# An LSTM layer: the sums of Wx's blocks move to GpSimd, and the seven-product pairs begin at step 22

### What does this kernel compute?

```python
xz = jnp.einsum('ntd,dk->ntk', x, Wx) + b
def step(carry, xz_t):
    prev_h, prev_c = carry
    z = xz_t + prev_h @ Wh
    ai, af, ao, ag = jnp.split(z, 4, axis=1)
    i, f, o, g = sigmoid(ai), sigmoid(af), sigmoid(ao), tanh(ag)
    next_c = f * prev_c + i * g
    next_h = o * jnp.tanh(next_c)
    return (next_h, next_c), next_h
return x + hs          # hs: all next_h
```

### What was edited?

TS goes from 28 to 22 and NA, the first step with the second pair of scales, from 24 to 22. TensorE does x units up to a fixed list of sums per step. The eight sums go from VectorE (steps 6 to 11, 14, 15) to GpSimd, in one row behind step 2's h product. The first four high parts go from ScalarE to VectorE (steps 9 and 10), the other four to ScalarE's steps 11 to 14. VectorE's low parts, scales and bias work come earlier: t_rest in steps 11 to 18, common_scales in 12, pair_bias in 13, pair_bias_change in 18. ScalarE makes the means of x in steps 5 to 10, three of them in step 5.

```diff
-    TS = 28
+    TS = 22
-    NA = 24
+    NA = 22
-    NXA = NA // XM
+    NXA = 3
-    LAG = 8
+
+    X_DUE = [XU * (t + AHEAD + 1) for t in range(N32)]
+    X_DUE += [X_DUE[-1] + 101 * (t - N32 + 1) // 10 for t in range(N32, TS - 4)]
+    X_DUE += [X_DUE[-1] + 7, XU * TS]
...
-                    for i in range(XU if t < LAG else XU - 1 if t < TS - 4 else XU // 3):
-                        if done < XU * min(TS, t + AHEAD + 1):
-                            x_part(done // XU, done // XU % U, done % XU, 1)
-                            done += 1
+                    while t < TS - 2 and done < X_DUE[t]:
+                        x_part(done // XU, done // XU % U, done % XU, 1)
+                        done += 1
...
-                if 5 <= t < 12:
-                    for n in range(NXA + 2 * (t - 5), min(NXA + 2 * (t - 4), NX)):
+                if 5 <= t < 11:
+                    for n in range(NXA if t == 5 else NXA + 2 * t - 9, NXA + 2 * t - 7):
                         x_mean(n)
-                if 15 <= t < 23:
-                    i, piece = (t - 15) % 4, (t - 15) // 4
+                elif 11 <= t < 15:
                     act.wait_ge(t_summed, 8)
-                    t_half(i, piece)
+                    t_half(t - 11, 1)
...
+            def t_half(i):
+
+                dve.wait_ge(t_summed, 4)
+                nc.vector.tensor_scalar(t_hi[i][:, 0:TW // 2].rearrange("p (j c) -> p j c", j=NS),
+                                        wx_block(*((0, 1), (0, 0), (1, 1), (1, 0))[i], 0), w_scale[0], None,
+                                        ALU.mult).then_inc(t_hi_first, 1)
...
-                elif 6 <= t < 12:
-                    t_sum(t - 6)
+                elif 9 <= t < 11:
+                    t_half(2 * t - 18)
+                    t_half(2 * t - 17)
+                elif 11 <= t < 19:
+                    t_rest(t - 11)
+                if t == 11:
+                    x_most(1)
                 elif t == 12:
-                    x_most(1)
+                    common_scales(1)
                 elif t == 13:
-                    common_scales(1)
-                elif 14 <= t < 16:
-                    t_sum(t - 8)
-                elif 16 <= t < 24:
-                    t_rest(t - 16)
-                if t == 15:
                     pair_bias()
-                elif t == 19:
+                elif t == 18:
                     pair_bias_change()
...
         @block.gpsimd
         def _(pool):
+            def t_sum(n):
...
+                if n > 0:
+                    pool.wait_ge(t_summed, n)
+                nc.gpsimd.tensor_tensor(wx_block(*a, piece), wx_block(*a, piece), wx_block(*b, piece),
+                                        op).then_inc(t_summed, 1)
+
             for i in range(4):
+                if i == 3:
+
+                    pool.wait_ge(w_lo_ready[0], NP)
+                    pool.wait_ge(z_done, 3)
+                    for n in range(8):
+                        t_sum(n)
```

More of the change, by code:

```diff
@@ L129, in lstm_residual_kernel @@
         t_summed = sem("t_summed")
-        t_hi_ready = sem("t_hi_ready")
+        t_hi_first = sem("t_hi_first")
+        t_hi_rest = sem("t_hi_rest")
         t_lo_ready = sem("t_lo_ready")
@@ L455, in t_half @@
                 nc.scalar.activation(t_hi[i][:, s].rearrange("p (j c) -> p j c", j=NS), src, ACT.Copy,
-                                     scale=w_scale[0]).then_inc(t_hi_ready, 1)
+                                     scale=w_scale[0]).then_inc(t_hi_rest, 1)
             def x_mean(n):
@@ L531, in _ @@
                         seed_pair(t % U)
+                    if k + 2 == 0:
+                        act.wait_ge(scales_ready, 2)
+                        act.wait_ge(t_lo_ready, 4)
                     if k + 2 >= 0:
@@ L700, in t_rest @@
                 src = wx_block(*((0, 1), (0, 0), (1, 1), (1, 0))[i], piece)
-                dve.wait_ge(t_hi_ready, n + 1)
+                if piece == 0:
+                    dve.wait_ge(t_hi_first, i + 1)
+                else:
+                    dve.wait_ge(t_hi_rest, i + 1)
                 nc.vector.scalar_tensor_tensor(out=t_lo[i][:, s].rearrange("p (j c) -> p j c", j=NS), in0=src,
@@ L852, in _ @@
         def _(pool):
-            for i in range(4):
+            def t_sum(n):
+                piece, i = n // 4, n % 4
+                if i == 0:
+                    a, b, op = (1, 1), (0, 1), ALU.subtract
+                elif i == 1:
+                    a, b, op = (0, 1), (0, 0), ALU.subtract
+                elif i == 2:
+                    a, b, op = (0, 0), (1, 1), ALU.add
+                else:
+                    a, b, op = (1, 0), (0, 0), ALU.subtract
+                if n > 0:
+                    pool.wait_ge(t_summed, n)
+                nc.gpsimd.tensor_tensor(wx_block(*a, piece), wx_block(*a, piece), wx_block(*b, piece),
+                                        op).then_inc(t_summed, 1)
+            for i in range(4):
+                if i == 3:
[3 more added lines that the diff above has]
+                        t_sum(n)
                 pool.wait_ge(most_ready, i + 1)
```

### What did one profiled run look like?

One profiled execution on the slowest core, in us unless ns is written; L12 is line 12 of the kernel. 1 busy time (PEld: TensorE's weight loads), 2 busy tenths in 40 slices (PEclk: granted clock), 3 DMA queues, 4 the chain that ended last, 5 costly groups with the idle time before them and its releaser, 6 DMA issues.

```text
span 672.0 us, 38500 instructions
## 1 busy us (share of the span) xinstructions
PE 654.9 (97%) x15736; PEld 425.7 (63%) x15736; DVE 521.3 (78%) x2449; ACT 416.0 (62%) x1464; POOL 1.9 (0%) x8
## 2 busy tenths in 40 slices
PE   7989999999999999999999999999999999999994
PEld 2323444444667777776777777777777767777762
DVE  3977787788787878778787878878787877878764
ACT  2575895775666666566666656666665656666552
POOL 0000000000000000000000000000000000000000
PEclk9999999999999999999999999999999999999999
DMA  8970000000000000000000000000000000000000
GB/s 326 414 290 10 18 10 19 18 12 18 20 12 20 16 16 8 16 16 11 12 16 16 8 16 16 15 8 16 16 8 16 16 16 8 16 16 8 18 19 17
DMA packets 13154, 26.20 MB, mean 39 GB/s; under 512 B 1456, under 2 KB 9904, under 8 KB 12080
## 3 DMA queue, kind: packets, MB, share of 16 engines
q1 hardware_dynamic: 13104, 25.50, 10.1%
HBM read 17.10 MB, written 8.39 MB: 38 GB/s over the span
## 4 chain that ended last, share of the span: by engine, by line
PE 87%; DVE 8%; DMA 2%; ACT 2%; issue 1%; SPq 0%; POOL 0%; ACTq 0%; DVEq 0%
PE z L224 53%; PE z L266 33%; DMA wx<-in_wx 2%; DVE wx_lo L589 1%; DVE c L633 1%; DVE wx_hi L769 1%; DVE wh_lo L589 1%; ACT wh_hi L498 1%; DVE ig L627 1%; DVE c L622 1%; ACT ifo L391 0%; DVE wx_magn L762 0%; DVE cT L638 0%; DVE oT L652 0%; ACT z L405 0%
## 5 line engine op out<-in xcount | busy, mean ns | idle before, releaser
L391 ACT ACTIVATE ifo<-z 128x128 f32<-128x128 f32 x256 | 71.8, 281 | 189.3 <-PE z L224 186.9
L266 PE MATMUL z<-wh,wx 128*32 128x256 f16 x4800 | 148.8, 273 | 0.0
L622 DVE TENSOR_TENSOR c<-ifo,c 128x64 f32<-128x64 f32 x256 | 57.6, 225 | 103.8 <-ACT ifo L391 103.4
L266 PEld LDWEIGHTS z<-wh,wx 128*32 128x32 f16 x4800 | 131.1, 97 | 10.7
L224 PE MATMUL z<-wh_hi,hT_hi 128*32 128x512 f16 x1936 | 126.2, 380 | 5.5 <-DVE hT_hi L675 5.5
L224 PE MATMUL z<-wh_lo,hT_hi 128*32 128x512 f16 x1936 | 125.9, 379 | 0.0
L224 PE MATMUL z<-wh_hi,hT_lo 128*32 128x512 f16 x1936 | 125.9, 379 | 0.0
L266 PE MATMUL z<-wx_hi,wx 128*32 128x256 f16 x2400 | 112.1, 273 | 0.0
L402 ACT ACTIVATE tanhcT<-cT 128x64 f32<-128x64 f32 x256 | 65.8, 257 | 39.8 <-DVE cT L638 34.7
L224 PEld LDWEIGHTS z<-wh_hi,hT_lo 128*32 128x32 f16 x1936 | 53.7, 97 | 50.7
L224 PEld LDWEIGHTS z<-wh_lo,hT_hi 128*32 128x32 f16 x1936 | 53.7, 97 | 50.7
(11 more groups left out here) (79 smaller groups left out, 790.4 us busy)
## 6 DMA issues: line engine op xcount, KB each, us to landing
out_y<-y SPq DMA_DIRECT2D x64, 128.0 KB, 1.7
x_all<-in_xT SPq DMA_DIRECT2D x15, 512.0 KB, 15.9
wx<-in_wx SPq DMA_DIRECT2D x4, 1024.0 KB, 11.6
wh<-in_wh SPq DMA_DIRECT2D x4, 1024.0 KB, 18.8
x_all<-in_xT SPq DMA_DIRECT2D x1, 320.0 KB, 3.1
bias_raw<-in_bias SPq DMA_DIRECT2D x1, 256.0 KB, 2.8
x_all<-in_xT SPq DMA_DIRECT2D x1, 192.0 KB, 21.6
hT<-in_h0T SPq DMA_DIRECT2D x1, 64.0 KB, 15.1
```

The costliest lines, as they stand in the source:

```text
L266: mm = pe.matmul(z[u][j * B:(j + 1) * B, part * H2:(part + 1) * H2], a[:, first + i * B:first + (i + 1) * B], b(i, j), start=False, stop=True,
L391: nc.scalar.activation(ifo_if[:, :, s], z_if[:, :, s], ACT.Sigmoid, scale=unscale).then_inc(if_ready, 1)
L622: nc.vector.tensor_tensor(c[:, s], ifo[:, HS + s.start:HS + s.stop], c[:, s], ALU.mult).then_inc(fc_ready, 1)
```

### How long did it take before?

| | before |
|---|---|
| time, median of 3 (lowest to highest) | 673.38 us (672.88 to 673.88) |
| profiled execution: time, span | 673.82 us, 672.0 us |
| TensorE busy | 654.9 us, 97% |
| VectorE busy | 521.3 us, 78% |
| ScalarE busy | 416.0 us, 62% |
| GpSimd busy | 1.9 us, 8 instructions |
| share of the chain that ended last: TensorE, VectorE, ScalarE | 87%, 8%, 2% |
| mean granted TensorE clock | 0.999 of full speed |

### What happened to the run time?

The kernel now needs 19.7% more time.

| | before | after |
|---|---|---|
| time, median of 4 (lowest to highest) | 673.13 us (671.08 to 673.88) | 805.31 us (805.03 to 805.82) |
| ratio after/before, 95% interval | | 1.1972 (1.195 to 1.1994) |
| span of the profiled execution | 672.0 us | 803.6 us |

What follows compares the result with a forecast made beforehand. TensorE sets the pace, bounded by the recurrent chain at about 4.92 us a step. Terms −1.8 + 1.2 + 0.6 + 0.8 + 3 gave about +3.8, so 677.2 us, range 672.8 to 683.0.

Steps and rivals of the forecast that it cites:

- The 104 steps behind it: From 160.27 us to the end: they average 4.92 us a step before; the forecast sum has no term for them.
- The term for GpSimd's sums holding up VectorE: Behind step 2's product: eight sums, 9.8 us at VectorE's 1.22 each, hold VectorE a third of that; hT about 3 us later.
- The chain as the floor of a step: Gates on ScalarE, cell on VectorE, then hT_hi: about ten x units per step take 4.92 us at best.
- the gain of the earlier seven products: Seven products six steps earlier: at best seventeen steps at 4.92 instead of 5.03 us, −1.8 us.
- The late helpers of the thin steps: Thinner steps have no slack for late helpers: +1.2 us in step 12, +0.6 in step 18, +0.8 for ScalarE.
- VectorE's step 12 with scales, low parts and x split together: Ahead of cell 13: t_rest and split_x on top of common_scales, 1.28 + 0.4 against 0.39 us idle; about +1.2 us.
- Step 18: t_rest, pair_bias_change and xa_rest come together in this step: an estimated +0.6 us.
- ScalarE in steps 5 to 10: Three means in step 5 against 0.93 us idle, each 1.06 + 0.19; ScalarE stays slower in steps 7 to 10: +0.8 us.
- The direction: Whole kernel: slower, chance 0.68, against 0.20 for within 0.2% and 0.12 for faster.

### Why was the prediction wrong?

**The main cause is where TensorE's code lies, and the prediction had no term for it.** It summed what the change does to work, waits and engine order in the steps up to 24. The 104 steps behind it, most of them in the main loop, it took over unchanged, at nothing more; that is the step that failed. It gave 677 us with a range up to 683, and 805.3 us were measured. The new schedule makes the unrolled steps ahead of the main loop 432 TensorE instructions longer (216 more matmuls: a pair of steps in seven products of half-width matmuls has 168 for x, in twelve units a step 96). This moves the unchanged loop of 1,613 instructions so that it touches eight blocks of 256 instead of seven. From then on it is loaded again in each pass: 9 packets of the instruction queue a pass, 14 times; with 2 for the longer program that is 128 packets more than before. TensorE idles 4.9 to 5.5 us at each jump back, and the granted clock, 1.00 ahead of the first stall, is 0.50 in the 4 us behind it. That is 116.6 of the 131.6 us between the spans. Two experiments show that the place of the loop does it: 72 added instructions ahead of the changed kernel's loop brought 691.1 us and 38 packets; the kernel before, with 80 taken away so that its loop lies in its blocks as in the change, took 790.2 us and 162 packets, one run. That it is the count of eight blocks, and not the place of the loop's head in its block, is argued and not shown, as the loop had the same length in every kernel.

The Trainium skill, "Runtime: NRT & Kernel Launch", section "Instruction fetch mechanics", says that code is fetched in blocks of 16 KiB (256 instructions), that TensorE holds 128 KiB of it, and that a taken branch whose target is not in the current window of two pages waits until the target page is fetched. The trace agrees in the size of the packets (0.59 MB in 36) and in the stall at the branch. It differs on the window of two pages: the kernel before jumps back over seven blocks without a wait, and its instruction queue moves nothing from 250 to 600 us. In these runs a loop that touches seven blocks stayed loaded and one that touches eight did not.

**The second cause was named, but priced at a fifth.** The term for GpSimd's sums holding up VectorE was 3 us, a third of 9.8. In the kernel with 72 added instructions, cutting the sums to 4 of 1024 columns saved 16.6 us. Two sizes were off. A sum takes GpSimd 2.65 us on average, 2.34 at the least, not VectorE's 1.22. And VectorE does not lose a share of the sum's time: each two-input instruction can wait for a whole sum, so that instructions of 0.22 us took 2.36, four of them in one cell, and the two splits of Wh before it 6.67 instead of 2.47. All of this lay on the recurrent chain; TensorE idled 13.8 us for it, where the same wait was 0.4 with the sums cut, and then ran a part of step 4's product at half clock (5.47 instead of 3.64 us; mean granted clock 0.64 from 60 to 75 us). The Trainium skill, "SBUF — State Buffer", section "Who interferes with whom", says that a VectorE instruction with two inputs from SBUF, the on-chip memory, contends with a GpSimd instruction that reads SBUF, that the pair of ports they share is an exclusive lock, and that a VectorE instruction with at most one SBUF input, outside the two-port modes, does not contend. The trace agrees: instructions with two inputs are held for about the length of a sum (2.36 us), the transpose with one is not (0.23 us).

**The chain as the floor of a step: right.** The forecast was that a step with ten units of x takes 4.92 us, no less, as the recurrent chain sets it. With the sums cut the steps without a late helper take 4.93 (the seventeen steps from 7 on take 86.8 us, less 3.1 of waits, 4.93 each; before they took 85.5). So the gain of the earlier seven products was 85.5 − 83.8 = 1.7 us, where 1.8 was forecast.

**The late helpers of the thin steps: right in place, near in size.** VectorE's step 12 with scales, low parts and x split together: forecast 1.2, measured a wait of 1.36 us. Step 18: 0.6 and 0.75. ScalarE in steps 5 to 10: forecast 0.8; waits of 0.50 and twice 0.23, about 1.0, none of it at the three means of step 5, where the wait is 1.11 us against 1.10 before. Together 3.1 us of waits against 2.6 forecast; with the gain, steps 7 to 23 took 1.3 us more than before, where the terms gave 0.8. With both causes above removed the kernel took 674.57 us against 674.07.

**The direction was right for a minor reason.** The held-up VectorE, which the prediction named, is about an eighth of the loss (16.6 of 132 us); nearly all the rest is the reload, which it did not name. Without the sums' contention and the loop's position the change is neither faster nor slower.

### What carries over to other kernels?

Count the instructions in front of a long loop whenever a change alters unrolled code, even far from the loop: a loop can be loaded again in every pass because of where it begins (here 6.3 blocks long, safe over seven blocks and not over eight), and the sign is an instruction queue with more packets than the program has blocks, with waits on "issue" at the loop's head. Elementwise work on GpSimd that reads SBUF isn't free beside a latency chain on VectorE: price it as whole-instruction blocking, each two-input VectorE instruction waiting up to one GpSimd instruction, and place it where VectorE has slack. Short pieces may help too; that was not run, only sums of 4 columns in place of 1024. When steps are thinned to the length of the chain, a helper that was hidden before can become a wait (here 3.1 us in seventeen steps).

### What did the runs show of the hardware?

- TensorE's loop of 1,613 instructions, 6.3 blocks of 256, was loaded once when it touched seven blocks (36 to 38 packets in all, five kernels) and in every pass when it touched eight (162 to 164 packets, three kernels); then 9 packets of 16 KB go with each pass, one more than the eight touched. Other loop lengths were not run.
- The price of a reload depended on the head's place: with the loop 32 instructions further back a pass took 36.0 us instead of 37.5, for the same 164 packets.
- An idle time of 5.3 us was followed by a granted clock of 0.50 from 241 to 245 us. A pass lost 8.2 us in all, so an estimated 2.9 us beyond the idle time.
- Beside GpSimd's sums of mostly 2.34 to 2.44 us, VectorE's two-input instructions of 0.21 us came out as 2.36 and 0.21 us in turn. The sums were held up too: the longest took 3.21 us.
